# Feed-forward products of six groups as three float32r products, with new orders on VectorE and ScalarE

### What is the reference?

```python
def attn(x):                       # linear attention, causal, per head
    q, k, v = x @ W_q.T, x @ W_k.T, x @ W_v.T
    phi_q, phi_k = elu(q) + 1, elu(k) + 1
    # chunked: inter-chunk part from a running state, intra-chunk part masked
    y = (phi_q @ state_prefix + tril(phi_q @ phi_k.T) @ v) / clip(denominator, 1e-6)
    return y @ W_o.T

def ffn(x):
    x_prev = shift_by_one_token(x)
    xr = mu_r * x + (1 - mu_r) * x_prev
    xk = mu_k * x + (1 - mu_k) * x_prev
    r = sigmoid(xr @ W_r.T)                          # the gate
    return r * (square(relu(xk @ W_k.T)) @ W_v.T)    # keys, then values

x = x + attn(layernorm(x))
x = x + ffn(layernorm(x))
```

### What does the change do?

The feed-forward weights get a float32r part and a rest (`f_hi`, `f_lo`), and so do the mixed inputs `xk`, `xr` and the squared keys `act_k`. Keys and gate use them for groups 0 to 5 (`SPLIT` is 6), the values for the same groups, those of the loop. Groups 6 and 7 go on as before. ScalarE rounds, VectorE subtracts. The residual sum of a group moves from GpSimd to VectorE, one round later. The clears of the second buffers move: `v_pair` to VectorE, `k_par` to GpSimd, `v_state` to another place on ScalarE. `round_x` goes ahead of half of the `v_pair` copies, `keep_x2T` ahead of the last quarter. Three of the five `keep_warm` products go. The declarations of new tiles and semaphores, and the last group's part, are left out here.

```diff
             at = (slot + c % 2) % SLOTS * CHUNK
             return slice(at, at + CHUNK)
+
+        SPLIT = LAST - 1
         def live(m):
...
                     par_mask[:, :].unsqueeze(1).unsqueeze(3).to_broadcast([P, CHUNKS * KB * TILES, 2, CHUNK]),
                     ALU.mult).then_inc(q_par_ready, 1)
-            def residual(m):
-
-                pool.wait_ge(gated_ready, m + 1)
-                if m >= 2:
-                    pool.wait_ge(out_stored[m % 2], 16 * (m // 2))
-                g.tensor_tensor(out_sb[:, m % 2], gated[:, :], x2[:, m % 2], ALU.add).then_inc(out_ready, 1)
-
             def clear_keys(n):
                 g.memset(k_par[:, n], 0.0).then_inc(k_zeroed, 1)
...
                     rstd(i + 1, ve1, rstd1, ve1_ready, rstd1_ready)
                 if i >= 1:
                     rstd(i - 1, ve2, rstd2, ve2_ready, rstd2_ready)
-                if i >= 2:
-                    residual(i - 2)
+                if i == 0:
+                    pool.wait_ge(probs_ready, 1)
+                    clear_keys(1)
             for t in range(TILES):
                 pool.wait_ge(ve2_ready, LAST + 1 + t)
                 g.tensor_tensor(rstd2[:, t:t + 1], ve2[:, t:t + 1], minus_half[:, t:t + 1],
...
                 every = v_pair[:, n].rearrange("p c t b r s w -> p (c t b r s w)")
                 a.activation(every, zeros[:, :].to_broadcast([P, CHUNKS * TILES * KB * 2 * SLOTS * VW]),
                              ACT.Copy).then_inc(v_zeroed, 1)
-
-            def clear_keys(n):
-
-                every = k_par[:, n].rearrange("p r t d -> p (r t d)")
-                a.activation(every, zeros[:, :].to_broadcast([P, 2 * TILES * D]), ACT.Copy).then_inc(k_zeroed, 1)
             def round_x(m):
...
                 act.wait_ge(relu_k_ready, m + 1)
                 if m >= 1:
+                    act.wait_ge(act_lo_ready, m)
+                a.activation(act_k[:, :], relu_k[:, :], ACT.Square).then_inc(act_k_ready, 1)
+
+            def round_act(m):
+
+                act.wait_ge(act_k_ready, m + 1)
+                if m >= 1:
                     act.wait_ge(pe_fo, m)
-                a.activation(act_k[:, :], relu_k[:, :], ACT.Square).then_inc(act_k_ready, 1)
+                a.activation(act_hi[:, :], act_k[:, :], ACT.Copy).then_inc(act_hi_ready, 1)
+
+            def round_xr(m):
+
+                act.wait_ge(xr_ready, KB * (m + 1))
+                if m >= 1:
+                    act.wait_ge(pe_r, m)
+                a.activation(xr_hi[:, :], xr[:, :], ACT.Copy).then_inc(xr_hi_ready, 1)
+
+            def round_xk(m):
+
+                act.wait_ge(xk_ready, KB * (m + 1))
+                if m >= 1:
+                    act.wait_ge(pe_fk, m)
+                a.activation(xk_hi[:, :], xk[:, :], ACT.Copy).then_inc(xk_hi_ready, 1)
+
+            def round_f():
+
+                act.wait_ge(f_ready, NW - FR)
+                for j, n in enumerate((FK, FR, FV)):
+                    a.activation(f_hi[:, j], f_t[:, n - FR], ACT.Copy).then_inc(f_hi_ready, 1)
             def half_sigmoid(m):
...
             for i in range(MACROS):
                 raw(i, ps_q, q_relu, q_exp, pe_q, phi_q_ready, q_raw_ready)
                 if i == 1:
-                    clear_pairs(1)
-                    clear_keys(1)
+                    clear_values(1)
+                    round_f()
                 if i >= 2:
                     relu_keys(i - 2)
                     square(i - 2)
+                    round_xr(i - 2)
+                    round_act(i - 2)
                 raw(i, ps_k, k_relu, k_exp, pe_k, phi_k_ready, k_raw_ready)
                 if i == 0:
                     weights_hi(LATE)
...
                 keys_by_token(i)
                 if i >= 2:
                     half_sigmoid(i - 2)
-                values_for_pairs(i, range(CHUNKS))
+                values_for_pairs(i, (0, 1))
                 if i + 1 < MACROS:
                     round_x(i + 1)
-                if i == 0:
-                    clear_values(1)
+                values_for_pairs(i, (2,))
                 if i >= 1:
                     keep_x2T(i - 1)
+                values_for_pairs(i, (3,))
+                if 1 <= i <= SPLIT:
+                    round_xk(i - 1)
             round_y_last(0)
             round_y_last(1)
             relu_keys(LAST - 1)
...
                     v.tensor_copy(w_o_sorted[:, d], w_nat[:, WO, d].rearrange("p (g r v) -> p r g v", r=2, v=DH))\
                      .then_inc(w_o_ready, 1)
+            def clear_pairs(n):
+
+                v.memset(v_pair[:, n].rearrange("p c t b r s w -> p (c t b r s w)"), 0.0).then_inc(v_zeroed, 1)
+
             def ones_columns(n):
                 dve.wait_ge(v_zeroed, 2 * (n + 1))
...
                                            in1=x2T[:, m % 2, c, 0:MACRO], op0=ALU.mult,
                                            op1=ALU.add).then_inc(signal, 1)
+            def rest_xk(m):
+
+                dve.wait_ge(xk_hi_ready, m + 1)
+                if m >= 1:
+                    dve.wait_ge(pe_fk, m)
+                v.tensor_tensor(xk_lo[:, :], xk[:, :], xk_hi[:, :].bitcast(F32),
+                                ALU.subtract).then_inc(xk_lo_ready, 1)
+
+            def rest_xr(m):
+
+                dve.wait_ge(xr_hi_ready, m + 1)
+                if m >= 1:
+                    dve.wait_ge(pe_r, m)
+                v.tensor_tensor(xr_lo[:, :], xr[:, :], xr_hi[:, :].bitcast(F32),
+                                ALU.subtract).then_inc(xr_lo_ready, 1)
+
+            def rest_act(m):
+
+                dve.wait_ge(act_hi_ready, m + 1)
+                if m >= 1:
+                    dve.wait_ge(pe_fo, m)
+                v.tensor_tensor(act_lo[:, :], act_k[:, :], act_hi[:, :].bitcast(F32),
+                                ALU.subtract).then_inc(act_lo_ready, 1)
+
+            def rest_f():
+
+                for j, n in enumerate((FK, FR, FV)):
+                    dve.wait_ge(f_hi_ready, j + 1)
+                    v.tensor_tensor(f_lo[:, j], f_t[:, n - FR], f_hi[:, j].bitcast(F32),
+                                    ALU.subtract).then_inc(f_lo_ready, 1)
+
             def gate(m):
                 dve.wait_ge(pe_fo, m + 1)
...
             for i in range(MACROS):
                 if i >= 1:
                     keep_state(i - 1, 1)
+                if i == 1:
+                    clear_pairs(1)
                 if i == 0:
                     sort_w_o()
                     ones_columns(0)
                 if i >= 1:
                     normalise(i - 1, 0)
                 if i >= 2:
-                    mix(i - 2, mu_r_sb, xr, pe_r, xr_ready)
+                    mix(i - 2, mu_r_sb, xr, xr_hi_ready, xr_ready)
                 feature_map(i, q_exp, q_relu, phi_q, q_raw_ready, (q_par_ready,), phi_q_ready)
+                if i >= 1:
+                    normalise(i - 1, 1)
                 if i + 1 < MACROS:
                     statistics1(i + 1)
-                if i >= 1:
-                    normalise(i - 1, 1)
+                if i == 1:
+                    ones_columns(1)
+                if i >= 2:
+                    rest_xr(i - 2)
+                feature_map(i, k_exp, k_relu, phi_k, k_raw_ready, (pe_ktok,), phi_k_ready)
+                if i == 0:
+                    weights_lo((WO,))
+                if i >= 1:
+                    rest_y(i - 1)
                 if i + 1 < MACROS:
                     normal1(i + 1)
-                feature_map(i, k_exp, k_relu, phi_k, k_raw_ready, (pe_ktok,), phi_k_ready)
                 if i == 1:
-                    ones_columns(1)
-                if i == 0:
-                    weights_lo((WO,))
-                if i >= 1:
-                    rest_y(i - 1)
+                    rest_f()
+                if i >= 2:
+                    rest_act(i - 2)
+                if i >= 3:
+                    residual(i - 3)
+                if i >= 1:
                     residual1(i - 1)
                     statistics2(i - 1)
                 mask_scores(i, 0)
+                if i >= 1:
+                    normal2(i - 1)
                 keep_state(i, 0)
-                if i >= 1:
-                    normal2(i - 1)
+                if i == 0:
+                    mask_scores(0, 1)
                 if i + 1 < MACROS:
                     rest_x(i + 1)
                 if i >= 2:
...
                 if i == LAST:
                     normalise(LAST, 0)
                 if i >= 1:
-                    mix(i - 1, mu_k_sb, xk, pe_fk, xk_ready)
-                if i < LAST:
+                    mix(i - 1, mu_k_sb, xk, xk_hi_ready, xk_ready)
+                if 0 < i < LAST:
                     mask_scores(i, 1)
+                if 1 <= i <= SPLIT:
+                    rest_xk(i - 1)
             normalise(LAST, 1)
             rest_y_last(0)
-            mix(LAST - 1, mu_r_sb, xr, pe_r, xr_ready)
+            mix(LAST - 1, mu_r_sb, xr, xr_hi_ready, xr_ready)
+            residual(LAST - 2)
             rest_y_last(1)
```

(79 more changed lines are left out.)

### Where does the old version spend its time?

One profiled execution on the slowest core, in us unless ns is written; L12 is line 12 of the kernel. 1 busy time (PEld: TensorE's weight loads), 2 busy tenths in 40 slices (PEclk: granted clock), 3 DMA queues, 4 the chain that ended last, 5 costly groups with the idle time before them and its releaser, 6 DMA issues.

```text
span 184.4 us, 7439 instructions; the slowest of 8 cores (180.8 to 184.4 us)
## 1 busy us (share of the span) xinstructions
PE 173.0 (94%) x3224; PEld 150.5 (82%) x3224; DVE 130.3 (71%) x353; ACT 113.9 (62%) x282; POOL 38.8 (21%) x43
## 2 busy tenths in 40 slices
PE   6599969999999999999999999999999999989992
PEld 6499858997889788988799779878897889778691
DVE  5647543856993789677995699469947973778863
ACT  8639996489248942895459644982589328934250
POOL 5105000501050133213041125013501330120200
PEclk9969987999999999999999999999999999999998
DMA  5980000002000003000300030001000100010011
GB/s 120 249 249 12 5 0 4 0 5 60 4 4 0 4 17 104 2 4 4 117 0 5 4 114 4 0 7 59 4 0 4 37 27 0 5 60 4 0 57 58
DMA packets 6848, 6.50 MB, mean 35 GB/s; under 512 B 928, under 2 KB 6816, under 8 KB 6816
## 3 DMA queue, kind: packets, MB, share of 16 engines
q1 hardware_dynamic: 6816, 6.03, 11.2%
HBM read 3.93 MB, written 2.10 MB: 33 GB/s over the span
## 4 chain that ended last, share of the span: by engine, by line
PE 43%; ACT 23%; DVE 16%; issue 11%; DMA 4%; SPq 1%; POOLq 0%; POOL 0%; DVEq 0%; ACTq 0%
PE bank L906 13%; ACT v_pair L436 13%; PE bank L915 6%; ACT v_state L429 5%; DMA w_nat<-in_L_attn_W_v_dram 4%; PE bank_y L1044 4%; PE bank_y L1056 3%; DVE state L664 2%; DVE probs L651 2%; ACT k_par L414 2%; PE bank L923 2%; ACT xT_hi L396 2%; DVE gated L739 2%; PE bank L1066 2%; DVE shift L718 2%
## 5 line engine op out<-in xcount | busy, mean ns | idle before, releaser
L436 ACT ACTIVATE v_pair<-bank 32x128 f32<-32x128 f32 x128 | 34.9, 273 | 2.9
L325 POOL TENSOR_TENSOR q_par<-phi_q,par_mask 128x1024 f32<-128x1024 f32 x8 | 15.2, 1894 | 53.4 <-DVE phi_q L641 53.4
L318 POOL TENSOR_TENSOR rstd<-ve,minus_half 128x2 f32<-128x2 f32 x15 | 10.4, 695 | 50.6 <-DVE ve L613 49.9
L906 PE MATMUL bank<-xT_hi,w_hi 128*128 128x256 f32 x64 | 15.3, 323 | 1.6 <-DVE xT_lo L633 1.5
L429 ACT ACTIVATE v_state<-bank 32x512 f32<-32x512 f32 (+3 forms) x32 | 16.1, 578 | 0.5 <-DVE v_pair L598 0.3
L697 DVE TENSOR_TENSOR x<-x_sb,bank_y 128x512 f32<-128x512 f32 x7 | 4.8, 688 | 15.5 <-PE bank_y L915 15.5
L403 ACT ACTIVATE q_relu<-bank 128x512 f32<-128x512 f32 x8 | 4.8, 598 | 16.1 <-PE bank L906 16.1
L633 DVE TENSOR_TENSOR xT_lo<-bank,xT_hi 128x512 fp32r<-128x512 f32 x8 | 5.5, 692 | 12.5 <-ACT xT_hi L396 12.5
L337 POOL TENSOR_TENSOR out_sb<-gated,x 128x512 f32<-128x512 f32 x6 | 9.6, 1600 | 20.9 <-DVE gated L739 20.9
L923 PE MATMUL bank<-xk,f_t 128*128 128x256 f32 x56 | 13.9, 391 | 0.0
L906 PEld LDWEIGHTS bank<-xT_hi,w_hi 128*128 128x128 f32 x64 | 10.7, 207 | 3.7 <-DVE xT_lo L633 3.2
(11 more groups left out here) (172 smaller groups left out, 432.9 us busy)
## 6 DMA issues: line engine op xcount, KB each, us to landing
x_sb<-in_L_attn_x_dram SPq DMA_DIRECT2D x8, 256.0 KB, 3.1
out_dram<-out_sb SPq DMA_DIRECT2D x7, 256.0 KB, 2.2
w_nat<-in_L_attn_W_q_dram SPq DMA_DIRECT2D x1, 256.0 KB, 4.4
w_nat<-in_L_attn_W_k_dram SPq DMA_DIRECT2D x1, 256.0 KB, 5.1
w_nat<-in_L_attn_W_v_dram SPq DMA_DIRECT2D x1, 256.0 KB, 6.9
w_nat<-in_L_attn_W_o_dram SPq DMA_DIRECT2D x1, 256.0 KB, 7.2
w_nat<-in_L_ffn_W_r_dram SPq DMA_DIRECT2D x1, 256.0 KB, 7.7
w_nat<-in_L_ffn_W_k_dram SPq DMA_DIRECT2D x1, 256.0 KB, 8.5
```

Source lines behind the costliest of these rows:

```text
L318: g.tensor_tensor(out[:, :], ve[:, :], minus_half[:, :], ALU.pow).then_inc(signal, 1)
L325: g.tensor_tensor(q_par[:, m % 2].rearrange("p b g r q -> p (b g) r q"), phi_q[:, :, :].rearrange("p b (g q) -> p (b g) q", q=CHUNK).unsqu ...
L436: a.activation(v_pair[key_rows(slot, c), m % 2, c].rearrange("p t b r s w -> p (t b) r s w")[:, :, :, slot, 0:DH], pairs[c * CHUNK:(c + 1) ...
L906: last = mm(ps[:, m], w[:, n, c, m * P:(m + 1) * P], o[:, c], start=j == 0, stop=j == len(parts) - 1)
```

### How fast was the old version?

| what | value |
|---|---|
| profiled execution: own time, span of the slowest core | 186.21 us, 184.4 us (core 0) |
| spans of the other cores | 180.8 to 181.8 us |
| mean granted clock of TensorE: core 0, others | 0.979, 0.998 to 1.000 |
| busy, TensorE matmul | 173.0 us (94%) |
| busy, VectorE | 130.3 us (71%) |
| busy, ScalarE | 113.9 us (62%) |
| busy, GpSimd | 38.8 us (21%) |
| granted clock 26 to 36 us: core 0, others | 0.83, 1.00 |
| VectorE, rest of 128x512 (L633), mean | 692 ns |
| VectorE, two mixes of 128x256: beside GpSimd's sum, alone | 1.79 us, 0.87 us |
| VectorE idle in a late round, for xT_hi (L633), for the projection (L697) | 1.35 us, 2.27 us |
| ScalarE, one pass of 128x512 (L396), one | 0.60 us |

### What did the forecast say?

TensorE was taken to bound the kernel, busy 19.37 of 19.53 us a round. The sum was 185.87 - 5.0 (products) - 2.3 (rounding order) - 1.2 (fillers) = 177.4 us, range 174.5 to 181.5.

### What happened to the run time?

Faster: a run takes 4.4% less time than it did.

| | before | after |
|---|---|---|
| time, median (lowest to highest) | 185.32 us (183.87 to 186.05), 4 runs | 176.94 us (176.72 to 177.11), 4 runs |
| profiled execution: own time, slowest core's span | 186.21 us, 184.4 us | 176.85 us, 174.8 us |
| fastest core's span | 180.8 us | 171.8 us |

The ratio is 0.9556, with a 95% interval of 0.9491 to 0.9622: 8.4 us less.

A forecast was written before the change was run, and what follows sets the result against it.

The forecast's parts named there:

- 0.83 us a group, 5.0 us in all, from the products alone: Feed-forward products, groups 0 to 5: some 0.29 us off gate and values each, 0.25 off keys; six groups give 5.0 us.
- For the keys it took off 0.25 us: Keys product: whole takes 1.79 us, three float32r products of that size 1.44 to 1.60; some 0.25 us off.
- the mix would be quicker: VectorE's mix, 1.79 us beside GpSimd's sum and 0.87 us alone, should be quick again once the sum moves.
- VectorE follows with 17.4 us of work in a round of 18.7: VectorE, late round: about 1.9 us added to 15.48, placed where it waited, so it keeps up with TensorE.
- The head gives 3.5 us: First rounds: 2.3 us from the earlier xT rounding plus 1.2 us from two dropped fillers.
- the rounding order (2.3 us): First queries of group 1: eight v_pair copies (2.36 us) now come after xT_hi, a filler is gone; 2.3 us counted.
- the fillers (1.2 us): Round 1: two dropped fillers of 1.5 us each, but PE then waits for yn and phi_k; 1.2 us for both.
- Nothing is counted for the clock: Half clock seen from 26 us on: idle too short to say whether it moves, so no term.
- The strongest way to the other side: VectorE's waits stay, its four operations behind them: rounds of 22.3 us, 199 us; slower by over 1% given 0.03.

### Why the time came out as forecast, and which steps missed

The kernel went from 185.32 to 176.94 us (ratio 0.9556, 0.9491 to 0.9622). The forecast was 177.4 us: 5.0 us from the six groups' cheaper products and 3.5 us from the first two rounds. The total is right, in part by luck: on an undisturbed core the products gave 0.8 us less than their term and the head 0.7 us less, 2.4 us that stood in no term came on top, and the slowest core kept only a part of it all.

**Main cause.** TensorE was busy 19.37 of 19.53 us in a late round, so what shortens its work shortens the round. Twelve float32r matmuls take less of it than four whole float32 ones. With the three filler products back and the feed-forward products whole again, the kernel took 181.36 us; with the fillers alone back 176.35 us. On a core without disturbance, at full clock in both, the same step is 114.79 to 110.62 us over six rounds, or 19.12 to 18.37 us in a late one. That is 4.2 of the 9.0 us by which the fastest core fell (180.8 to 171.8 us). The new orders and the moved sum gave 2.4 us more in these rounds, and the first two rounds 2.8 us.

**"0.83 us a group, 5.0 us in all, from the products alone": the size is near for the products, and a term is missing.** A late round fell by 1.16 to 1.18 us, and only 0.75 us of it are the products, 4.2 us over the rounds. The forecast had compared the bare durations of the products in the chain of waits. For gate and values that was sound (1.73 against 1.44 us forecast, 1.43 and 1.42 us measured). For the keys it took off 0.25 us, though the float32r products of the same form took 1.60 us beside 1.79 us; 1.62 us were measured. The other 0.43 us of a late round came from the new orders together with the moved sum: TensorE's waits for two results of VectorE, yn (0.15 us before the second attend) and xn behind the values product, are gone in the late rounds compared, and with whole products but all the orders and the moved sum kept a late round took 19.12 us against 19.55 us before. Over the rounds that is 2.4 us (117.17 to 114.79), so the rounds gave about 6.5 us and not 5.0. The forecast had seen that the mix would be quicker, but used it only to show that VectorE would keep up, and put TensorE's waits at nothing. How the 2.4 us divide between orders and sum is open.

The Trainium skill, "FP8 and Floating Point Precision", section "TensorE Precision Notes", says that true FP32 makes four passes through the array. If a float32r product is one such pass, which is an assumption here, three of them would be an estimate of 0.75 of the time. The chain of waits has 1.43 against 1.73 us for the gate, 0.83, and from start to next start it is 1.52 against 1.73 us, 0.88, so the trace has the direction and less of the size.

**"VectorE follows with 17.4 us of work in a round of 18.7": right that it follows, too high in the size.** It is busy 16.34 of 18.37 us. The mix that took 1.79 us beside GpSimd's sum takes 0.88 us, as forecast. Not forecast was the small addition `ve`, which took 1.01 us beside GpSimd's `q_par` and takes 0.17 us since the order changed. With the sum alone put back on GpSimd the mix took 1.79 us again, TensorE waited 0.53 us a round for xk_lo (the rest of the keys' input, which VectorE computes behind the mix), and the rounds took 113.65 instead of 110.6 us. Without the move of the sum, then, about 3 us of the gain in the rounds would have been lost on an undisturbed core. The timed value was 177.0 us all the same, which the spread of the slowest core (next step) hides. The Trainium skill, "SBUF — State Buffer", section "Who interferes with whom", says that VectorE and GpSimd share a pair of ports to SBUF under an exclusive lock. The trace agrees in direction: the mix loses 0.91 us while it lies beside the sum for 1.11 us (96.79 to 97.90 us).

**"The head gives 3.5 us": mis-sized for the slowest core.** The head (here from the first scores of group 0 to those of group 1) of an undisturbed core fell from 19.24 to 16.43 us, 2.8 us. The forecast added the rounding order (2.3 us) and the fillers (1.2 us), but they overlap: the order is worth 2.25 us where the fillers are gone and 1.04 us where they stand, since a filler covers a part of the wait. (The rounding order is that of ScalarE in the first round, where `round_x` goes ahead of half of the `v_pair` copies.) The timed kernel sees less still. With fillers and old rounding order both back it took 177.38 us, only 0.4 us more than the changed kernel and inside the intervals. The fillers alone back made it 176.35 us, no slower at all, though the undisturbed core paid 1.8 us for them.

**"Nothing is counted for the clock": a missing term, its size open.** In both profiled executions the slowest core is the one that ran an early stretch at a lower clock (granted 0.79 between 8 and 16 us; before, also between 24 and 32 us), 3.6 us behind the fastest before and 3.0 us after. In this pair the slowest core gained 9.6 us and the fastest 9.0, so the clock does not explain why the medians differ by only 8.4 us. What the executions do show is the lag of the slowest core behind the fastest: 3.0 to 3.6 us in all four of the changed kernel, but 0.8 to 2.4 us in twelve of the kernel before that were timed beside the experiments, and 1.1 to 1.8 us in four with the fillers back. One of the lagging cores had the full clock, so the lag is not the clock alone. It is not tied to the missing fillers either: with the sum alone put back on GpSimd they are missing too, and the lag was 0.8 to 2.6 us. Where the first queries of group 1 wait long the clock becomes the larger part: with the rounding of round 0 alone put late again and the fillers gone, seven of eight cores fell to 0.50 to 0.80 between 24 and 32 us around an idle stretch of 2.96 to 2.99 us, and the kernel took 179.8 and 180.6 us. With the fillers back and the same late rounding the idle stretch is 1.55 to 1.58 us and no core fell. So it is the early rounding that keeps this idle short where the fillers are gone.

**The strongest way to the other side** was that VectorE's waits stay with its added work behind them, rounds of 22.3 us and 199 us in all. It did not happen: the work fell into those waits, and TensorE has no idle time in the late round of 18.37 us.

**Open.** Which cores meet a slow stretch between 8 and 16 us, and why, was not tried: TensorE's instructions there are the same in all these kernels, and it shows on none to three of eight cores. Nor is it known where the spread at full clock comes from (177.0 to 179.9 us with whole products and fillers); a part is idle time of 0.2 to 0.9 us that TensorE shows with no releaser. So the differences of under 1 us between the medians, the value of the dropped fillers among them, are not settled.

### What carries over to other kernels?

Where TensorE is full, the bare durations of its products price them well: they said 0.78 us a round here, and 0.75 us were measured. The short waits between products are a term of their own: they gave another 0.4 us a round that no duration shows, so list every one of them, with what the change does to it. A helper engine that is not the bottleneck is worth relieving if its results arrive just in time: a sum on GpSimd, which is mostly idle, cost TensorE 0.53 us a round through the mix that it held up. Before reading a small gain or loss off a time that goes by the slowest of eight cores, look at the spans and clocks of all cores; the undisturbed cores here agree within 0.1 us a round, while the timed value did not show a sum that costs them 2 to 3 us.

### What did the runs show of the hardware?

- Around 2.96 to 2.99 us of TensorE idle in the second round the granted clock fell to 1.2 GHz for a while on seven of eight cores and stayed full on the eighth, which had idled 2.99 us. After 0.6 us (the kernel after) it fell on none there, and after 1.54 to 1.58 us with fillers around it on one of sixteen (the kernel before, and the one with its head).
- A mix of two 128x256 operations on VectorE takes 0.88 us alone and 1.79 us beside a 128x512 sum on GpSimd that lasts 1.67 us.
- An addition over 128x2 numbers on VectorE takes 0.17 us alone. Started 0.9 us into a 128x1024 product on GpSimd of 1.90 us it takes 1.01 us and ends with that product (113.23 and 113.21 us).
- A float32 product that follows on float32 transposes starts 0.44 us after them (gate), a float32r one 0.35 us; for the values 0.49 and 0.42 us.
